# Layer 1's attention scores of a two-layer graph network: computed from fp32 q and k, and a second time transposed

### What is the reference?

```python
# layer 0
q, k, v = heads(x @ Wq), heads(x @ Wk), heads(x @ Wv)
e = q @ k.T;  e = where(e >= 0, e, 0.2 * e)
h = softmax(where(adj > 0, e, NEG)) @ v
x = LN(concat([LN(h), x]) @ Wffn.T) + x
# layer 1
q, k = heads(src @ Wq + bq), heads(src @ Wk + bk)
scores = einsum('bhid,bhjd->bhij', q, k) / sqrt(dh)
attn = softmax(scores, axis=-1)
for r in range(4):
    v_r = heads(src @ Wv[r] + bv[r])
    out = out + einsum('bhij,bhjd->bhid', attn * (adj_matrix == r), v_r)
x = LN(src + out @ Wo + bo)
x = LN(x + gelu(x @ W1 + b1) @ W2 + b2)
```

### Which lines change?

Layer 1's q and k stay fp32 and are neither split nor stacked: a head's 32 channels lie on 32 partitions, and the scores of four heads are computed by four matmuls on the four row groups of the array, one bank each. `S1` in VectorE takes the negated row maximum as before; ScalarE's `S1` computes the exponential in place and keeps only its sum. `H1` writes the negated maxima of four heads as a high and a low part into `shift`, transposes it and copies it to `shiftT`. `T1` on TensorE now adds, in the same banks, ones times `shiftT` and the transposed scores k q, and ScalarE's new `T1` takes their exponential into SBUF (`PT1`), which VectorE multiplies by the masks. The transposes of P, the banks G1, T1 and layer 0's output bank O0 are gone; layer 0's values and its output use T0, and v1 one bank where it had two. The host no longer permutes the weights of q and k. All engines have new orders.

```diff
 ORDER_TEXTS = {
     "PE": """
-T0.4/1 A0.0/1 v1.1/2 R0.7/1 T0.5/1 S1.0/2 v1.2/2 T0.6/1 S1.1/2 v1.3/2 S1.2/2 T0.7/1 X1/3 S1.3/2 T1.0/2
-A0.1/1 F1.0/3 o0/1 T1.1/2 v0/0 F1.1/3 T1.2/2 N0/1 F1.2/3 S1.4/2 S1.5/2 T1.3/2 L0.0/1 S1.6/2 L0.1/1 k0/0
-T1.4/2 A1.0.0/2 A1.0.1/2 A1.0.2/2 A1.0.3/2 q0/0 F1.3/3 T1.5/2 S1.7/2 F2.0/3 T1.6/2 F2.1/3 R0.0/0 F2.2/3
-T1.7/2 R0.1/0 F2.3/3 T0.0/0 x1/1 A1.1.0/2 A1.1.1/2 R0.2/0 A1.1.2/2 q1/1 T0.1/0 R0.3/0 A1.1.3/2 k1/1 T0.2/0
-R0.4/0 Z1/2 v1.0/1 R0.5/0 T0.3/0 W1/2 R0.6/0
+R0.6/1 W1/3 T0.5/1 H1.0/2 R0.7/1 v1.1/2 T1.0/2 T0.6/1 v1.2/2 X1/3 T0.7/1 A0.1/1 F1.0/3 o0/1 v1.3/2 S1.1/2
+F1.1/3 N0/1 F1.2/3 L0.0/1 L0.1/1 k0/0 A1.0.0/2 A1.0.1/2 A1.0.2/2 H1.1/2 q0/0 T1.1/2 A1.0.3/2 x1/1 v0/0
+F1.3/3 R0.0/0 q1/1 k1/1 R0.1/0 F2.0/3 F2.1/3 T0.0/0 R0.2/0 F2.2/3 S1.0/1 T0.1/0 R0.3/0 F2.3/3 A1.1.0/2
+A1.1.1/2 T0.2/0 A1.1.2/2 R0.4/0 T0.3/0 A1.1.3/2 R0.5/0 A0.0/0 Z1/2 v1.0/1 T0.4/0
 """,
     "DVE": """
-S0.3/1 R0.4/1 W1/3 S0.4/1 k1/2 R0.5/1 v1.0/2 S0.5/1 R0.6/1 r1/3 S0.6/1 R0.7/1 S1.0/2 v1.1/2 S0.7/1 S1.1/2
-X1/3 v1.2/2 v1.3/2 S1.2/2 S1.3/2 T1.0/2 O0/1 T1.1/2 N0/1 T1.2/2 S1.4/2 T1.3/2 S1.5/2 S1.6/2 F0/1 k0/0 Y0/1
-T1.4/2 q0/0 m0/0 T1.5/2 S1.7/2 T1.6/2 R0.0/0 V1/2 S0.0/0 T1.7/2 R0.1/0 m1/1 S0.1/0 x1/1 R0.2/0 r2/3 S0.2/0
-R0.3/0 q1/1 Y1/3
+O0/1 S1.4/2 S1.5/2 N0/1 S1.6/2 v1.3/2 T1.2/2 T1.3/2 S1.7/2 F0/1 k0/0 H1.1/2 Y0/1 V1/2 m0/0 q0/0 T1.4/2 x1/1
+T1.5/2 R0.0/0 T1.6/2 S0.0/0 R0.1/0 T1.7/2 S0.1/0 R0.2/0 m1/1 S0.2/0 R0.3/0 S1.0/1 S0.3/0 S1.1/1 S1.2/1 r2/3
+R0.4/0 S1.3/1 S0.4/0 R0.5/0 Y1/3 W1/2 S0.5/0 v1.0/1 R0.6/0 H1.0/1 S0.6/0 r1/2 R0.7/0 v1.1/1 S0.7/0 X1/2
+T1.0/1 T1.1/1 v1.2/1
 """,
     "ACT": """
-X1/3 o0/1 S1.2/2 F1.0/3 F1.1/3 S1.3/2 N0/1 S1.4/2 S1.5/2 S1.6/2 k0/0 F1.2/3 q0/0 F1.3/3 S1.7/2 S0.0/0 x1/1
-S0.1/0 T0.0/0 v0/0 q1/1 T0.1/0 S0.2/0 V1/2 k1/1 T0.2/0 S0.3/0 S0.4/0 T0.3/0 S0.5/0 T0.4/0 T0.5/0 S0.6/0
-S1.0/1 T0.6/0 S0.7/0 S1.1/1 T0.7/0
+T0.1/1 S0.2/1 S1.0/2 S0.3/1 T0.2/1 T0.3/1 V1/3 S0.4/1 o0.0/1 S1.1/2 S0.5/1 T0.4/1 S1.2/2 S1.3/2 T0.5/1
+H1.0/2 S0.6/1 T1.0/2 T0.6/1 S0.7/1 T1.1/2 T0.7/1 X1/3 o0.1/1 T1.2/2 T1.3/2 F1.0/3 F1.1/3 N0/1 F1.2/3 S1.4/2
+k0/0 S1.5/2 S1.6/2 S1.7/2 H1.1/2 q0/0 T1.4/2 T1.5/2 x1/1 T1.6/2 F1.3/3 T1.7/2 v0/0 S0.0/0 q1/1 T0.0/0 k1/1
+S0.1/0
 """,
     "POOL": """
-r1/2 O0/0 b1/1 e0/0 F0/0 Y0/0 X1/2 r2/2 Y1/2
+O0/1 X1/3 e0/1 b1/2 F0/1 Y0/1 r2/3 Y1/3 r1/2
 """,
     "SP": """
-load_xT/0 load_adj/0 h1/2 k0/0 q0/0 h0/0 q1/1 k1/1 load_xTf/0 load_adjT/0 load_x/0 Y1/3
+load_xT/0 load_adj/0 load_xTf/1 load_adjT/1 k0/0 load_x/0 q0/0 h0/0 Y1/3
 """,
 }
 ORDERS = {engine: [(name.split(".")[0], *map(int, name.split(".")[1:]), int(lag))
...
-        M1 = sb("M1", [P, T, R, T * P], BF16)
-        qh1, ql1, kh1, kl1 = (sb(a, [P, C, N], F32R) for a in ("qh1", "ql1", "kh1", "kl1"))
-        Qs1, Ks1 = (sb(a, [ST, Q, N], F32R) for a in ("Qs1", "Ks1"))
+        M1 = sb("M1", [P, R, T, N], BF16)
+        q1T, k1T = (sb(a, [P, C, N]) for a in ("q1T", "k1T"))
         V1 = sb("V1", [P, R, T, D])
-        P1 = sb("P1", [P, 2, 2, N])
-        A1 = sb("A1", [P, R, Q, T, T * P])
-        nb1 = sb("nb1", [P, U, 2])
+        PT1 = sb("PT1", [P, 2, T, N])
+        A1 = sb("A1", [P, R, Q, T, N])
+        nb1 = sb("nb1", [P, T, H])
+        shift = sb("shift", [P, T, P])
+        shiftT = sb("shiftT", [P, 1, T * P], F32R)
+        ones = sb("ones", [P, P], F32R)
...
-        S0, G0, T0, O0 = bank("S0"), bank("G0"), bank("T0"), bank("O0")
-        S1, G1, T1, O1 = bank("S1"), bank("G1"), bank("T1"), bank("O1")
+        S0, T0, G0, O1 = bank("S0"), bank("T0"), bank("G0"), bank("O1")
+        S1 = [bank(f"S1_{q}") for q in range(Q)]
...
-            def q1(n):
-                sp.wait_ge(q1_ready, n + 1)
-                sp.wait_ge(second1_used, n + 1)
-                stack4((qh1, ql1, qh1), Qs1, q1_stacked, 0)
-
-            def k1(n):
-                sp.wait_ge(k1_ready, n + 1)
-                sp.wait_ge(second1_used, n + 1)
-                stack4((kh1, kh1, kl1), Ks1, k1_stacked, 0)
-
-            def h1(n):
-                sp.wait_ge(q1_ready, n + 1)
-                sp.wait_ge(k1_ready, n + 1)
-                sp.wait_ge(first1_used, n + 1)
-                stack4((qh1, ql1, qh1), Qs1, q1_stacked, 1)
-                stack4((kh1, kh1, kl1), Ks1, k1_stacked, 1)
...
-                nc.scalar.copy(V0[:, :, :], two(O0)).then_inc(v0_ready, 1)
+                nc.scalar.copy(V0[:, :, :], two(T0)).then_inc(v0_ready, 1)
...
-            def o0(n):
-                act.wait_ge(av0_psum, n * C + C)
-                if later(n):
+            def o0(n, c):
+                act.wait_ge(av0_psum, n * C + c + 1)
+                if c == 0 and later(n):
                     act.wait_ge(ffn0_psum, n * T)
-                nc.scalar.copy(oT0[:, :, :], two(O0)).then_inc(oT0_ready, 1)
+                nc.scalar.copy(oT0[:, c, :], two(T0)[:, c, :]).then_inc(oT0_ready, 1)
...
             def S1_(n, u):
-                c, q, t = unit(u)
+                q = u % Q
                 act.wait_ge(bias1_ready, n * U + u + 1)
                 if u == 0 and later(n):
                     act.wait_ge(rinv1_ready, n)
+                for t in range(T):
+                    scores = two(S1[q])[:, t, :]
+                    last = nc.scalar.activation(scores, scores, ACT.Exp, bias=nb1[:, t, u:u + 1],
+                                                accum_out=sum1[:, t, u:u + 1])
+                last.then_inc(exp1_ready, 1)
+
+            def H1(n, c):
+                act.wait_ge(shiftT_psum, n * C + c + 1)
+                nc.scalar.copy(shiftT[:, 0, :], S1[0][:, 0:T * P]).then_inc(shiftT_ready, 1)
+
+            def T1_(n, u):
+                act.wait_ge(scoresT1, n * U + u + 1)
                 if u >= 2 or later(n):
-                    act.wait_ge(pT1_psum, n * U + u - 1)
-                for k in range(2):
-                    h = Q * c + q + k
-                    last = nc.scalar.activation(P1[:, u % 2, k, :], two([S1, G1][u % 2])[:, k, :], ACT.Exp,
-                                                bias=nb1[:, u, k:k + 1],
-                                                accum_out=sum1[:, t, h:h + 1])
-                last.then_inc(exp1_ready, 1)
+                    act.wait_ge(A1_ready, n * U + u - 1)
+                nc.scalar.activation(PT1[:, u % 2, :, :], two(S1[u % Q]), ACT.Exp).then_inc(PT1_ready, 1)
...
-            def q1(n):
-                dve.wait_ge(qh1_ready, n + 1)
-                low(ql1, S1, qh1, bqs).then_inc(q1_ready, 1)
-
-            def k1(n):
-                dve.wait_ge(kh1_ready, n + 1)
-                low(kl1, G1, kh1, col["L1_gnn_bk"]).then_inc(k1_ready, 1)
 
...
             def S1_(n, u):
                 dve.wait_ge(scores1, n * U + u + 1)
-                if u % 4 == 3:
-                    nc.vector.memset(held[:, u:u + 1], 0.0).then_inc([first1_used, second1_used][u // 4], 1)
-                nc.vector.tensor_reduce(nb1[:, u, :], two([S1, G1][u % 2]), AX.X, ALU.max, negate=True)\
-                    .then_inc(bias1_ready, 1)
+                nc.vector.tensor_reduce(nb1[:, :, u], two(S1[u % Q]), AX.X, ALU.max, negate=True).then_inc(bias1_ready, 1)
+
+            def H1(n, c):
+                heads = nb1[:, :, Q * c:Q * c + Q]
+                dve.wait_ge(bias1_ready, n * U + Q * c + Q)
+                if c == 0 and not later(n):
+                    dve.wait_ge(shift_begun, 1)
+                nc.vector.tensor_copy(shift[:, :, 0:P:DH].bitcast(F32R), heads).then_inc(shift_set, 1)
+                dve.wait_ge(shift_set, n * C + c + 1)
+                nc.vector.tensor_tensor(shift[:, :, 1:P:DH], heads, shift[:, :, 0:P:DH], ALU.subtract)\
+                    .then_inc(shift_ready, 1)
 
             def T1_(n, u):
-                c, q, t = unit(u)
-                dve.wait_ge(pT1_psum, n * U + u + 1)
+                q = u % Q
+                dve.wait_ge(PT1_ready, n * U + u + 1)
                 if u == 0:
                     dve.wait_ge(mask_ready, n + 1)
+                if u == 0 and later(n):
+                    dve.wait_ge(av1_psum, n * C * R)
                 if u == 4:
                     dve.wait_ge(av1_psum, (n * C + 1) * R)
-                probs = T1[:, :].rearrange("p (r k i) -> p r k i", r=1, k=2).to_broadcast([P, R, 2, T * P])
-                mask = M1[:, t, :, :].rearrange("p r (k i) -> p r k i", k=1).to_broadcast([P, R, 2, T * P])
-                nc.vector.tensor_tensor(A1[:, :, q:q + 2, t, :], probs, mask, ALU.mult).then_inc(A1_ready, 1)
+                probs = PT1[:, u % 2, :, :].rearrange("p (r j) i -> p r j i", r=1).to_broadcast([P, R, T, N])
+                nc.vector.tensor_tensor(A1[:, :, q, :, :], probs, M1[:, :, :, :], ALU.mult).then_inc(A1_ready, 1)
...
-                if later(n):
-                    pe.wait_ge(oT0_ready, n)
-                nodes(O0, [(xT0[:, c, :], wv0[:, c, :]) for c in range(C)]).then_inc(v0_psum, 1)
+                pe.wait_ge(k0_ready, n + 1)
+                nodes(T0, [(xT0[:, c, :], wv0[:, c, :]) for c in range(C)]).then_inc(v0_psum, 1)
...
```

(147 more changed lines are left out.)

### Where does the old version spend its time?

The page is one execution under the profiler, slowest core; times in us unless marked ns, Lnnn a source line. Parts: engine busy times, 40 slices in busy tenths (PEclk is TensorE's granted clock), DMA queues, the critical chain, the costliest instruction groups (busy, mean ns, idle before and its releaser), DMA issues. The chain is left out here.

```text
span 3967.1 us, 85152 instructions
## 1 busy us (share of the span) xinstructions
PE 3757.3 (95%) x27904; PEld 2959.5 (75%) x27904; DVE 3438.0 (87%) x7747; ACT 2275.3 (57%) x6275; POOL 900.3 (23%) x777
## 2 busy tenths in 40 slices
PE   5899999999999999999999999999999999999997
PEld 3677777777777777777777777777777777777775
DVE  3798898988988988988988988988988889889884
ACT  3455655655655656656556656556556556556552
POOL 0122222222222222222222222222222222222221
PEclk6999999999999999999999999999999999999999
DMA  4232332333323323323323323323323333333220
GB/s 122 75 87 71 79 86 73 79 79 78 81 72 83 84 69 82 86 67 82 88 67 81 87 67 81 87 70 79 87 71 79 82 76 80 75 81 83 70 68 25
DMA packets 310049, 309.46 MB, mean 78 GB/s; under 512 B 58368, under 2 KB 260608, under 8 KB 310016
## 3 DMA queue, kind: packets, MB, share of 16 engines
q1 hardware_dynamic: 307344, 309.03, 30.4%
q10 hardware_dynamic: 2672, 0.01, 0.0%
HBM read 90.71 MB, written 16.78 MB: 27 GB/s over the span
## 5 line engine op out<-in xcount | busy, mean ns | idle before, releaser
L713 DVE TENSOR_TENSOR A<-T,M 128x2048 f32<-128x2048 f32 x512 | 1170.8, 2287 | 69.2 <-PE T L838 35.7
L474 ACT ACTIVATE P<-P 128x256 f32<-128x256 f32 x1024 | 515.3, 508 | 445.1 <-DVE P L641 444.9
L838 PE MATMUL T<-ident,P 128*128 128x128 f32 x4096 | 631.1, 277 | 57.0 <-DVE A L713 42.7
L838 PEld LDWEIGHTS T<-ident,P 128*128 128x128 f32 x4096 | 477.5, 141 | 160.8 <-issue 109.4
L762 PE MATMUL G<-w_sb,gT 128*128 128x256 f32 x2048 | 489.8, 382 | 16.3 <-ACT gT L560 16.3
L762 PE MATMUL G<-at,w_sb 128*128 128x256 f32 x2048 | 494.4, 384 | 4.9 <-ACT gT L560 3.8
L762 PE MATMUL O<-A,V 128*32 128x256 f32 x8192 | 497.1, 384 | 0.7 <-DVE A L713 0.7
L390 POOL TENSOR_TENSOR rs_b<-ve_b,minus_half 128x2 f32<-128x2 f32 x128 | 112.6, 880 | 1530.5 <-DVE ve_b L583 1530.5
L762 PEld LDWEIGHTS G<-at,w_sb 128*128 128x128 f32 x2048 | 380.6, 191 | 80.2 <-issue 25.9
L762 PE MATMUL S<-Ks,Qs 96*128 96x256 f32 x1536 | 381.5, 330 | 44.8 <-DMA Qs<-qh 18.6
L762 PEld LDWEIGHTS G<-w_sb,gT 128*128 128x128 f32 x2048 | 369.6, 190 | 70.0 <-ACT gT L560 29.5
(11 more groups left out here) (121 smaller groups left out, 7048.0 us busy)
## 6 DMA issues: line engine op xcount, KB each, us to landing
Ks<-kh SPq DMA_DIRECT2D x1024, 64.0 KB, 2.0
Qs<-qh SPq DMA_DIRECT2D x1024, 64.0 KB, 2.0
Ks<-kl SPq DMA_DIRECT2D x512, 64.0 KB, 2.0
Qs<-ql SPq DMA_DIRECT2D x512, 64.0 KB, 2.0
xT<-in_xT SPq DMA_DIRECT2D x64, 256.0 KB, 4.2
adj_in<-in_adj SPq DMA_DIRECT2D x64, 256.0 KB, 4.4
xTf<-in_xT SPq DMA_DIRECT2D x64, 256.0 KB, 2.9
adjT_in<-in_adjT SPq DMA_DIRECT2D x64, 256.0 KB, 3.1
```

Source lines behind the costliest of these rows:

```text
L474: last = nc.scalar.activation(pb[:, k, 0:N], pb[:, k, 0:N], ACT.Exp, bias=pb[:, k, N:N + 1], scale=-1.0, accum_out=sum0[:, t, h:h + 1])
L713: nc.vector.tensor_tensor(A1[:, :, q:q + 2, t, :], probs, mask, ALU.mult).then_inc(A1_ready, 1)
L838: last = nc.tensor.transpose(bank_[:, at:at + P], probs[:, k, P * j:P * j + P], ident[:, :])
```

### What were the times without the change?

| | |
|---|---|
| time, median of 3 runs | 3971.41 us (3968.05 to 3971.71) |
| profiled execution: time | 3968.86 us |
| profiled execution: span | 3967.1 us |
| TensorE busy (PE) | 3757.3 us, 95% |
| TensorE weight loads (PEld) | 2959.5 us, 75% |
| VectorE busy (DVE) | 3438.0 us, 87% |
| ScalarE busy (ACT) | 2275.3 us, 57% |
| GpSimd busy (POOL) | 900.3 us, 23% |
| mean DMA rate | 78 GB/s |

### Did it help?

About level: a run takes 0.15% less time than it did.

The changed kernel took 3964.60 us (median of 20 runs), the kernel before in the same series 3970.92 us. The ratio is 0.9985, 95% interval 0.9979 to 0.9992: 0.15% faster, measurable, and a small part of what was forecast. The profiled execution has a span of 3960.7 us against 3967.1.

A forecast was written before the change was run, and what follows sets the result against it. The prediction took TensorE to bound the kernel, VectorE 4.5 us behind. Per graph, 8.8 us leave and 5.5 come; of the 3.3 saved, 0.7 goes to waits: 57.7 us instead of 60.3, so 3971 becomes 3800 us, range 3690 to 3940.

The forecast's parts named there:

- TensorE falls by 3.3 to about 55.1 us: TensorE's busy time per graph: 58.4 us, less 8.8 us of work leaving, plus 5.5 us of work coming.
- what comes: TensorE per graph: 64 records of row-group matmuls 3.9 us, shift transposes 0.6, matmuls with ones about 1.0; together 5.5 us.
- What goes: TensorE per graph: layer 1's half of the transposes of P, 4.9 us, and its 16 stacked score matmuls, 3.9; together 8.8.
- VectorE lands near 52.5 us: VectorE per graph, from 53.9 us: loses q's and k's low parts, twice 1.8, gains 0.5 for the shift; mask products unchanged.
- ScalarE to about 41 us, with room: ScalarE per graph, from 35.7 us: eight more exponentials priced by the 582 ns copy and two small copies, 5.5 us.
- I give 0.7 us back to waits: Per graph, 0.7 of the 3.3 us lost: four score banks held together, layer 0 one bank fewer, VectorE closer behind.
- The strongest way to a slower kernel: Layer 1's row groups don't overlap: 245 ns a record, 15.7 us instead of 3.9, about 4450 us; slower overall given 0.14.

### Why was the prediction wrong?

The forecast was 3800 us (3690 to 3940), and the kernel took 3964.6 us against 3970.9. The direction was right, and nearly all of the size was missing.

**Main cause.** The forecast took TensorE's busy time for the limit, so that work taken from it would be time saved, all but 0.7 us. In neither kernel was it such a limit: from one graph to the next 60.00 us passed before and 60.09 after, although a graph's matmuls took 0.54 us less. Leaving out a quarter of the products of A with V, 1.9 us of TensorE a graph or some 120 us in all, made the kernel before only 16 us faster, and the changed kernel 31. Leaving all transposed scores out of the changed kernel, 2.15 us a graph or 138 us, gave 24. Leaving 24 of layer 1's 32 transposes a graph out of the kernel before gave 20 us. There the granted clock fell from 2.4 to 1.2 GHz for 3.4 us in half of the graphs, and those took 60.57 us; the others took 58.90, so that at the full clock this cut would be worth some 70 us by estimate, of a price of 170 to 240. So between an eighth and two fifths of what was taken away came back as time; the rest turned into waits. With the products cut, TensorE's idle time in the kernel before rose from 1.84 to 3.15 us a graph. TensorE looks full because its waits are short, about three a graph of 0.3 to 0.8 us.

**What the relief ran into.** In the changed kernel a path through layer 0's stacking (the DMAs that put the three parts of q and k on 96 partitions) became a limit: after q's low part is ready, 18 DMAs are issued one every 0.63 us, and the third unit of layer 0's scores waits for the last. This path takes 16.1 us from the first matmul of layer 0's q in both kernels. What shrank is the work of TensorE in front of that unit: without 8 of the DMAs it reaches the unit after 15.25 us in the changed kernel, and still after 16.29 in the kernel before. Cutting 8 of 24 of these DMAs a graph made the changed kernel 62 us faster and the kernel before not measurably so (ratio 0.9993, 0.9983 to 1.0002). That is the clearest single place where the gain went, and it lies in a layer whose computation the change hardly touches: what moved is the order around it and the bank it gave up. Which of those two did it was not tried, nor whether another order of the same work would have kept more of the gain. 62 us are about a third of the 170 forecast; the rest lies in the smaller relief, told below, and in waits that were not cut one by one: for layer 0's normalised output `h` (1.2 us a graph, 0.8 before) and for the last copy of layer 0's transposed weights `PT` ahead of their product with V (0.7 us, none before).

Step by step:

- "TensorE falls by 3.3 to about 55.1 us": it fell by 0.54, from 58.17 to 57.63 (a graph took 60.00 us and not the 60.3 assumed, which hardly moves the sum). The price of what comes was nearly right, 5.16 us for 5.5, and the row groups overlap, at 65 and 72 ns a record for the assumed 60. What goes was overpriced: 8.8 us by the busy rows, 6.66 by the distances from start to start, because transposes and short matmuls overlap with what stands beside them. Net 1.50 us, of which 0.96 were lost again to longer distances elsewhere in the stream.
- "VectorE lands near 52.5 us": it rose from 53.63 to 54.68. The low parts of q and k did leave. But one mask product in eight now takes 3385 ns instead of 2284, since both its inputs lie in SBUF while GpSimd works (1.1 us a graph), and the new order puts more of GpSimd's work over `negm`, layer 0's mask (662 to 1495 ns). The forecast saw that both operands were now in SBUF and put no price on it. This was not what took the gain: with GpSimd's work cut to a few columns VectorE had 3.6 us a graph less to do in the changed kernel and 1.5 in the kernel before, yet both became faster by about the same, 68 and 74 us.
- "ScalarE to about 41 us, with room": 40.40 us. The second exponential takes 596 ns for the 582 assumed.
- "I give 0.7 us back to waits": this is the term that failed most. All of the relief that came went to waits, open and hidden: of the net 1.50 us, 0.96 to longer distances and 0.63 to idle time, so that the period went from 60.00 to 60.09 us. The 6 us by which the kernel became faster come from the first and the last graphs, which the forecast did not look at, so that the direction came out right is luck.
- The strongest way to a slower kernel, row groups that don't overlap, did not come. The one that nearly came, a path through another queue that is as long as TensorE's work beside it, was not named.

What sets the time of the kernel before is only half known: not the amount of TensorE's work alone and not the stacking, as the cuts show; GpSimd's work and what hangs on it are worth 74 us of it. The trace suggests a path that alternates between TensorE and VectorE through the mask products and the layer norm to `h`. VectorE's own work was not cut alone, so that stays open.

### What carries over to other kernels?

An engine that is 95% busy in a kernel with four graphs in flight is not thereby the limit: before pricing work taken from it, leave a piece of such work out in its place and see what comes back (here between an eighth and two fifths), and look at the granted clock of that run too, since a fall of it can hide a part of the return. Price short matmuls by the distance from start to start, not by their busy row, which counts overlap with the neighbours. And when a change brings a new order, follow the longest path through queues of small DMAs as well; 18 issues of 0.63 us are a stage of 11 us, whatever the engines do. A stretch of TensorE's work gains nothing by being shorter than such a path beside it.

### What did the hardware show that was not expected?

A VectorE product with both inputs in SBUF took 3385 ns instead of 2284 when it began under GpSimd's additions of 128x512, 1.10 us more; with one input in PSUM it took 2289 ns under even longer GpSimd work, against 2286 without. The same shows in an instruction with one input: `negm` took 420 ns with GpSimd's work cut away and 1495 where one of its additions lay over it, and the copy of the reciprocals 671 instead of 427.

With 24 transposes a graph left out of the kernel before, the granted clock fell from 2.4 to 1.2 GHz for 3.4 us in 28 of 57 graphs, each time 0.4 to 1.3 us behind the second of two waits of TensorE, of 0.8 and 1.1 us. Such a graph took 60.57 us, 1.66 us more than one without (58.90), although TensorE had the same work and the same two waits in both.
